# An attention and mixture-of-experts block: the rewritten pipeline, with the blur on TensorE and the experts' first products in plain float32 on two row halves

**Profiler page.** One profiled execution on the slowest core, in us unless ns is written; L12 is line 12 of the kernel. 1 busy time (PEld: TensorE's weight loads), 2 busy tenths in 40 slices (PEclk: granted clock), 3 DMA queues, 4 the chain that ended last, 5 costly groups with the idle time before them and its releaser, 6 DMA issues.

```text
span 195.3 us, 2813 instructions
## 1 busy us (share of the span) xinstructions
PE 151.7 (78%) x674; PEld 85.0 (44%) x674; DVE 146.3 (75%) x522; ACT 101.2 (52%) x177; POOL 83.2 (43%) x85
## 2 busy tenths in 40 slices
PE   0095907992779988967999899989999749959942
PEld 0033504951554636443745465464464436422401
DVE  6694889799999999799655967977886584372531
ACT  0201903514493687566538876876885854441420
POOL 8354492079914725563520460253253244005270
PEclk9999995768585999999759999999999985975995
DMA  4995690330004500660271048019009205605401
GB/s 124 180 228 90 177 237 14 109 107 0 0 2 103 115 2 8 128 114 0 71 152 27 0 90 155 0 42 202 0 3 196 49 3 126 119 3 146 86 10 27
DMA packets 16629, 15.86 MB, mean 81 GB/s; under 512 B 6946, under 2 KB 11552, under 8 KB 16618
## 3 DMA queue, kind: packets, MB, share of 16 engines
q1 hardware_dynamic: 15626, 14.81, 33.6%
q0 software_dynamic: 368, 0.82, 2.8%
q10 hardware_dynamic: 624, 0.10, 0.4%
HBM read 12.73 MB, written 1.18 MB: 71 GB/s over the span
## 4 chain that ended last, share of the span: by engine, by line
DVE 22%; PE 22%; DMA 13%; issue 9%; SPq 1%; POOLq 1%; POOL 1%; DVEq 0%
DMA w_bc<-w_dram 11%; PE expert L894 6%; PE hidden L882 5%; DVE yw L632 4%; PE hidden L883 3%; DVE which L740 2%; DMA w_dram<-w_t 2%; PE values L1027 2%; PE small L987 2%; DVE w_sb L765 2%; DVE split L676 2%; PE mixed L1006 2%; DVE gap L738 1%; DVE best L733 1%; DVE xh L843 1%
## 5 line engine op out<-in xcount | busy, mean ns | idle before, releaser
L498 ACT ACTIVATE g_sb<-hidden,b_f 128x512 f32<-128x512 f32 x64 | 41.4, 684 | 34.6 <-PE hidden L883 34.4
L894 PE MATMUL expert<-g_sb,w_sb 128*64 128x512 f32 x128 | 38.2, 678 | 1.7 <-DVE yw L632 1.6
L882 PE MATMUL hidden<-x2t,w_hi 128*128 128x512 f32 x64 | 32.2, 503 | 0.1
L632 DVE SCALAR_TENSOR_TENSOR yw<-expert,b_sb,w_bc 128x512 f32<-128x512 f32 x32 | 23.7, 746 | 10.3 <-PE expert L894 5.3
L450 POOL TENSOR_TENSOR y<-yw 128x512 f32<-128x512 f32 x8 | 10.2, 1273 | 48.1 <-DVE yw L632 48.1
L883 PE MATMUL hidden<-x2t,w_lo 128*128 128x512 f32 x64 | 27.6, 431 | 0.0
L901 PE MATMUL expert<-mask,ident 128*128 128x512 bf16 x48 | 15.2, 473 | 9.7 <-DVE y_all L860 9.7
L882 PEld LDWEIGHTS hidden<-x2t,w_hi 128*128 128x128 f32 x64 | 13.3, 209 | 20.0 <-issue 15.8
L905 PE MATMUL turned<-ident,split 128*128 128x128 f32 x64 | 11.4, 305 | 13.6 <-DVE split L680 13.6
L453 POOL TENSOR_TENSOR y<-y,yw 128x512 f32<-128x512 f32 x8 | 10.3, 1291 | 14.8 <-DVE yw L632 14.8
L905 PEld LDWEIGHTS turned<-ident,split 128*128 128x128 f32 x64 | 7.3, 150 | 21.1 <-DVE split L680 16.3
(11 more groups left out here) (111 smaller groups left out, 308.1 us busy)
## 6 DMA issues: line engine op xcount, KB each, us to landing
w_bc<-w_dram SPq DMA_DIRECT2D x16, 512.0 KB, 6.0
x_sb<-in_x SPq DMA_DIRECT2D x3, 672.0 KB, 6.8
y_all<-y_all SPq DMA_DIRECT2D x6, 224.0 KB, 2.7
out<-h_all SPq DMA_DIRECT2D x8, 128.0 KB, 3.0
w_sb<-in_L_ffn_W POOLq DMA_DIRECT2D x3, 256.0 KB, 5.2
x_sb<-in_x SPq DMA_DIRECT2D x1, 560.0 KB
x_sb<-in_x SPq DMA_DIRECT2D x1, 336.0 KB, 5.5
x_sb<-in_x SPq DMA_DIRECT2D x3, 90.0 KB, 7.7
```

The lines of the kernel that those rows point to most:

```text
L498: nc.scalar.activation(g_sb[e][:], hidden[e % 2][:], ACT.Gelu, bias=b1_f[:, e:e + 1]).then_inc(g_ready, 1)
L632: V.scalar_tensor_tensor(out=yw[p][:], in0=expert[p % 2][:], scalar=b2_sb[:, p:p + 1], in1=w_bc[c.parity][:, p], op0=ALU.add, op1=ALU.mult ...
L882: MM(hidden[e % 2][:], w1_hi[:, e], x2, start=True, stop=False)
L894: last = MM(expert[p % 2][half * C:(half + 1) * C], w2_sb[:, e], g_sb[e][:], start=True, stop=True)
```

**Old kernel.**

| what | value |
|---|---|
| measured, median of 3 | 196.96 us (194.42 to 197.12) |
| span of the profiled execution | 195.3 us |
| TensorE busy | 151.7 us, 78% |
| VectorE busy | 146.3 us, 75% |
| ScalarE busy | 101.2 us, 52% |
| GpSimd busy | 83.2 us, 43% |
| chain that ended last | VectorE 22%, TensorE 22%, DMA 13%, issue 9% |

**Task.**

```python
def reference(x, taps, Wq, bq, Wk, bk, Wv, bv, gamma, beta, Wr, br, W1, b1, W2, b2):
    h = max_pool(conv3(max_pool(x, 2, 1), taps), 2, 2)      # (32, 128, 64)
    xn = layernorm(h)
    Q, K, V = xn @ Wq + bq, xn @ Wk + bk, xn @ Wv + bv
    attn = causal(Q @ K.T / 8)
    h = h + softmax(attn) @ V
    xn = layernorm(layernorm(h)) * gamma + beta
    logits = xn @ Wr + br                                   # 8 experts
    w = one_hot(top_k(logits, 2)) weighted by softmax(top_vals)
    for e in range(8):
        y += (gelu(xn @ W1[e] + b1[e]) @ W2[e] + b2[e]) * w[e]
    return h + y
```

**Patch.** The pipeline is written anew: it has no loop, and closing a tile reaches into a fifth stage (the output sum and the store). Four parts differ in substance. The layer-normed activations are no longer split: each stands twice, on both halves of the partitions, in plain float32, and even experts' first products use the lower row half of TensorE's array, odd ones' the upper. The logits are one plain float32 product per sequence, and Q, K and V come from weights laid out in two diagonal blocks. The blur is a product with three banded matrices on TensorE, with its two outputs met by a maximum. And the order within a step differs: VectorE now makes w_t after the attention's closing and the second layer norm.

```diff
-                MM(hidden[e % 2][:], w1_hi[:, e], x2, start=True, stop=False)
-                MM(hidden[e % 2][:], w1_lo[:, e], x2, start=False, stop=True).then_inc(hidden_done, 1)
+                if E * r + e >= 2:
+                    pe.wait_ge(g_ready, E * r + e - 1)
+                half = slice(e % 2 * C, (e % 2 + 1) * C)
+                MM(hidden[e % 2][:], w1_g[half, e // 2], x2t[r % 2][half], start=True, stop=True).then_inc(hidden_done, 1)
...
+                MM(even[:, 0:width], blur[:, 0], y_odd, start=True, stop=False)
+                MM(even[:, 0:width], blur[:, 1], y_even, start=False, stop=True).then_inc(z_done, 1)
+                MM(odd[:, 0:width], blur[:, 2], y_even, start=True, stop=False)
+                MM(odd[:, 0:width], blur[:, 1], y_odd, start=False, stop=True).then_inc(z_done, 1)
...
+                    MM(scores[:, 0, 0:2 * T], wqkv[:, 0], x1t[:], start=True, stop=True)
+                    MM(scores[:, 0, 2 * T:4 * T], wqkv[:, 1], x1t[:], start=True, stop=True).then_inc(qk_done, 1)
```

More of the change, by code:

```diff
@@ L34 @@
 P = 128
[L35 to L75, removed]
 def audio_tower(nc, x, taps, wq, bq, wk, bk, wv, bv, gamma, beta, wr, br, w1, b1, w2, b2, out, w_dram):
@@ L319, in _ @@
[L319 to L334, removed]
@@ L346, in step @@
[L346 to L352, removed]
-                    sp.wait_ge(w_spilled[c.parity], c.turns(16))
+            load_group(0)
+            sp.dma_start(x_sb[T - 1:T, :, 0:2], rows[T - 1:T]).then_inc(x_ends, 16)
@@ new lines, in _ @@
+            sp.dma_start(x_sb[T - 1:T, :, 2], rows[T - 1:T, :, 1]).then_inc(x_ends, 16)
+            for g in range(1, len(GROUPS)):
+                load_group(g)
+            def step(k):
+                r, o = k - 2, k - 4
+                if live(o):
+                    sp.wait_ge(o_ready, o + 1)
+                    sp.dma_start(out[J * o:J * (o + 1)].rearrange("j t c -> t j c"),
+                                 batches(h2_all, o)).then_inc(stored, 16)
+                if live(r):
+                    i, turns = r % 2, r // 2 + 1
+                    sp.wait_ge(w_t_ready, r + 1)
+                    sp.dma_start(w_dram[i].rearrange("(a t) -> a t", t=T), w_t[:]).then_inc(w_spilled[i], 16)
+                    sp.wait_ge(w_spilled[i], 16 * turns)
@@ L368, in _ @@
-            pipeline(sp, TILES, step)
+                            w_bc[i][half * C:(half + 1) * C],
+                            w_dram[i].rearrange("(p h t) -> h p t", h=2, t=N)[half].unsqueeze(0).to_broadcast([C, PAIRS, N]),
+                        ).then_inc(w_spread[i], 16)
+            for k in range(STEPS):
+                step(k)
             sp.wait_ge(stored, 16 * TILES)
@@ L477, in _, with turn_spread_1 @@
+            def turn_spread_1(n):
+                pool.wait_ge(ve1_ready, n + 1)
+                nc.gpsimd.tensor_tensor(rstd1[:], ve1[:], minus_half[:], ALU.pow).then_inc(rstd1_ready, 1)
+            turn_spread_1(0)
+            for half in range(2):
+                pool.dma_start(w1_sb[half * C:(half + 1) * C],
+                               w1.rearrange("(q s) c h -> s c q h", s=2)[half]).then_inc(ffn_main_in, 16)
             pool.dma_start(b1_sb[:], b1.rearrange("e h -> h e")).then_inc(ffn_main_in, 16)
@@ L488, in _ @@
             for half in halves:
-                act.dma_start(wqk[half, 0:DK], wq).then_inc(attn_in, 16)
-                act.dma_start(wqk[half, DK:2 * DK], wk).then_inc(attn_in, 16)
-                act.dma_start(wv_sb[half], wv).then_inc(attn_in, 16)
-            def gelu(c, e):
-                act.wait_ge(hidden_done, c.count(E, e + 1))
-                if not c.has_before(1) and e == 0:
-                    act.wait_ge(bias_ready, 1)
-                if c.has_before(1):
-                    act.wait_ge(expert_done, c.count(PAIRS, e // 2 + 1, back=1))
-                nc.scalar.activation(g_sb[e][:], hidden[e % 2][:], ACT.Gelu, bias=b1_f[:, e:e + 1]).then_inc(g_ready, 1)
@@ new lines, in _, with copy_even @@
+                for i, w in enumerate((wq, wk, wv)):
+                    act.dma_start(wqkv[half, i, half], w).then_inc(attn_in, 16)
+            for half in halves:
+                act.dma_start(bq_sb[half], bq.unsqueeze(1)).then_inc(attn_in, 16)
+                act.dma_start(bk_sb[half], bk.unsqueeze(1)).then_inc(attn_in, 16)
+            act.dma_start(bv_sb[:], bv.unsqueeze(0).to_broadcast([P, C])).then_inc(attn_in, 16)
+            def copy_even(g):
+                lo, hi = GROUPS[g]
+                width = (hi - lo) * C
+                even = (hidden, expert, hidden, expert, expert)[g][0]
+                act.wait_ge(z_done, 2 * g + 1)
+                if g >= 2:
+                    act.wait_ge(h_ready, g - 1)
+                nc.scalar.activation(z_even[g % 2][:, 0:width], even[:, 0:width], ACT.Copy).then_inc(z_even_ready, 1)
@@ L578, in step @@
-                if peeled == 1:
-                    multiply_terms(4)
-                if route:
-                    for e in range(4, EARLY):
-                        gelu(route, e)
-            pipeline(act, TILES, step)
+                    nc.scalar.activation(w1_g[:], w1_sb[:], ACT.Identity, scale=gamma_sb[:]).then_inc(ffn_w_ready, 1)
+                if k < 2:
+                    copy_even(k + 2)
+                if live(r):
+                    gelu(r, 0)
+                    gelu(r, 1)
+                    act.wait_ge(gap_ready, r + 1)
+                    nc.scalar.activation(tanh_gap[:], gap[:], ACT.Tanh, scale=0.5).then_inc(tanh_ready, 1)
+                    for e in range(2, E):
+                        gelu(r, e)
+                        if k == 2 and e == 3:
+                            copy_even(4)
@@ L586, in _ @@
+            copy_even(0)
+            for k in range(STEPS):
+                step(k)
         @block.vector
@@ new lines, in pool_z, with moments_1 @@
+                odd = (hidden, expert, hidden, expert, expert)[g][1]
+                dve.wait_ge(z_done, 2 * g + 2)
+                dve.wait_ge(z_even_ready, g + 1)
+                V.tensor_tensor(h_all[:, lo:hi].rearrange("p b c -> p (b c)"), odd[:, 0:width], z_even[g % 2][:, 0:width],
+                                ALU.max).then_inc(h_ready, 1)
+            def moments_1(n):
+                dve.wait_ge(h_ready, GROUP_OF[n] + 1)
+                for j in range(J):
+                    last = V.bn_stats(stats1[:, j], h_all[:, J * n + j])
@@ new lines, in moments_1, with normalise_1 @@
+                dve.wait_ge(mom1_ready, n + 1)
+                V.tensor_scalar(ve1[:], mom1[:, :, 1], EPS, None, ALU.add).then_inc(ve1_ready, 1)
+            def normalise_1(n):
+                dve.wait_ge(rstd1_ready, n + 1)
+                if n >= 1:
+                    dve.wait_ge(x1_turned, n)
+                for j in range(J):
+                    last = V.tensor_scalar(xh1[:, j % 2, j // 2], h_all[:, J * n + j], mom1[:, j, 0:1], rstd1[:, j:j + 1],
+                                           ALU.subtract, ALU.mult)
+                last.then_inc(xh1_ready, 1)
@@ new lines, in combine @@
+            def combine(d, q):
+                dve.wait_ge(expert_done, PAIRS * d + q + 1)
+                if q == 0:
+                    dve.wait_ge(w_spread[d % 2], 32 * (d // 2 + 1))
+                V.scalar_tensor_tensor(out=yw[q][:], in0=expert[q % 2][:], scalar=b2_sb[:, q:q + 1],
+                                       in1=w_bc[d % 2][:, q], op0=ALU.add, op1=ALU.mult).then_inc(yw_ready, 1)
+            logits = mixed[:].rearrange("p (j c) -> p j c", j=J)
+            pair_halves = mixed[:].rearrange("p (j s c) -> p j s c", j=J, s=2)
@@ L767, in step @@
-                if peeled == 2:
-                    add_terms(3)
-                if close and not routing_first:
-                    combine(close, 3)
-                if route:
-                    c = route
-                    dve.wait_ge(w_turned, c.count())
-                    if c.has_before(1):
-                        dve.wait_ge(w_spilled[1 - c.parity], c.turns(16, back=1))
-                    V.tensor_copy(w_t[:], turned[0:E * J, 0:T]).then_inc(w_t_ready, 1)
-                if close and routing_first:
-                    for p in range(PAIRS):
-                        combine(close, p)
@@ new lines, in step @@
+                if live(d):
+                    combine(d, 2)
+                if live(t):
+                    dve.wait_ge(rstd2_ready, t + 1)
+                    if t >= 1:
+                        dve.wait_ge(x2_turned, t)
+                    for j in range(J):
+                        last = V.tensor_scalar(xh2[:, j], h2_all[:, J * t + j].unsqueeze(1).to_broadcast([P, 2, C]), mom2[:, j, 0:1], rstd2[:, j:j + 1],
+                                               ALU.subtract, ALU.mult)
+                    last.then_inc(xh2_ready, 1)
@@ L863, in _ @@
+            pool_pairs(0)
             pool_pairs(1)
             pool_z(0)
-            moments_of_group(0)
-            pipeline(dve, TILES, step)
+            moments_1(0)
```

(149 more changed lines are left out.)

835 lines of the change are left out of this document (268 added, 567 removed).

**After the run.** The edit cost 5.7% of the run time.

The changed kernel takes 205.95 us (median of 4 runs, 204.92 to 208.52) against 196.38 us for the kernel before (median of 4): a ratio of 1.057, with a 95% interval from 1.046 to 1.068. It is slower. The profiled executions have spans of 203.1 and 195.3 us. Runs more than 1.5% above the fastest of their kernel are left out of the ratios, but not out of the medians.

What follows compares the result with a forecast made beforehand. The prediction took the loop through the routing weights (w_t, DRAM, spread, first combine) to bound steady tiles. Head 51.5, intervals 123 and tail 20.5 gave a 195 us span; it predicted 195.5 us measured, between 184 and 209.

Steps and rivals of the forecast that it cites:

- the loop through the routing weights: Steady tiles: VectorE's w_t, DRAM, spread back, first combine, next w_t; said to set the pace, about 18 us a tile.
- the sum over the intervals: Between first and last w_t: six intervals of about 18 us and one of 15, 123 us against 116.4.
- The verdict on the products: Experts' first products on TensorE: little gain by itself, a pair 1.01 us in plain float32 against 0.92 us.
- The rival that the prediction named: Row halves each wait for their gelu: 3 us more per tile, about 207 us; slower by over 2% had 0.32.
- The head: Start up to first w_t: blur moves to TensorE, first logits at 42 us instead of 50.1, w_t at 51.5.
- The tail: From the last w_t to the end: keeps its shape, 20.9 us before, 20.5 us in the forecast sum.

**Why the prediction was wrong.**

The kernel became 5.7% slower; forecast was no change, at 195.5 us, with a range up to 209 that held the 205.95. Main cause of the measured outcome: the interval between two tiles grew from 16.6 to 18.3 us on average, 11.9 us over seven intervals, and two things hold it there. One is the new order, in which w_t and the last combine come late. The other is the plain float32 first products, which ScalarE's gelus wait for. Four kernels of the new pipeline show both, by what they changed and measured (median, and in brackets the ratio to the kernel before beside it):

| | plain float32 products | one float32r pass |
|---|---|---|
| the new order | 206.0 us (1.057) | 202.4 us (1.030) |
| the order of before put back whole | 204.7 us (1.046) | 193.4 us (0.998) |

With both undone the kernel takes as long as the kernel before (0.993 to 1.004). Shorter products gain in either order, 5 us by the ratios in the new one and 9 in the old. The order gains 6 us beside short products; alone it gains 2 us, which is less than the noise (1.028 to 1.064 against 1.046 to 1.068).

The profiled executions show where these gains lie. From the second w_t to the last, six intervals, the changed kernel takes 107.9 us, with one pass 103.5, with the order put back 104.3, with both 99.8, and the kernel before 98.9. There the two gains, 4.4 and 3.6 us, simply add up to 8.2. What hides the order's gain in the total is the start: up to the second w_t that execution took 80.0 us instead of 75.3, with a granted clock of 0.57 to 0.69 in three stretches that together are 23 of the 31 us from the first w_t (in the changed kernel 0.66 in 5 of 20 us). This is one execution of each kernel.

That the order can cost this much is shown by the kernel before with nothing but w_t copied 3 us later: 214.3 instead of 194.6 us. That the products can is shown by the kernel before with only them exchanged: 209.5 instead of 194.6 us, though 7.2 of the 10.7 us between the spans fell in its tail, at half the clock, and four of its eight products stand alone, which none does in the changed kernel. One float32r pass is less work than the two passes of the kernel before, so the right column bounds what the products hold and is not the change's own addition.

Point by point:

- The length of the loop through the routing weights was forecast rightly. The prediction had 9.1 us from w_t to the first combine and 8.5 to 9 us from there to w_t, 18 us a tile; measured were 9.3 and 8.8, 18.1 us. It named the attention's closing and the second layer norm between the two. But this loop is not the only thing that holds a tile: with w_t and the last two combines put back to earlier places (204.2 us) no first combine waited for the weights between the second w_t and the sixth, and these intervals were still 18.3 to 19.9 us.
- The step that failed is that this one loop sets the pace of every tile, and with it the sum over the intervals: six of 18 us and one of 15, 123 us. Measured were 20.4, 18.1, 19.7, 18.1, 19.6, 17.3 and 15.1, 128.3 us. The 5.3 us missing lie in the three long ones. In the first, VectorE waited 3.97 us for the logits' product. The other two start with TensorE at 1.2 GHz instead of 2.4 (granted clock 0.50; the second product of experts 0 and 1 took 1.97 us at 98.15 and 1.08 us at 117.84), and the logits came late again: VectorE waited 2.1 us for them in the one, and in the other the first combine followed them without a wait for the weights. In the interval with the 2.1 us the spread also left 1.3 us later than usual, and the combine waited 0.76 us for it. The prediction had no term for a second path or for the clock.
- The verdict on the products, that TensorE gains or loses little, held for the array alone. A pair on two row halves takes 1.03 us, as was said from the pair on two column halves (1.01). With the products exchanged in the kernel before, a pair took 1.06 us and one product alone 1.05. The Trainium skill's page "TensorE: Matmul & The Clock Gate", Part 3, says that tiles in different row groups run at once; by that rule the trace agrees. But two of four pairs took 1.7 and 1.4 us, since the second product waits for a gelu to free its bank. By the same view TensorE spends 5.2 us a tile on these products where it spent 5.0; the prediction's 0.92 us a pair would be 3.7, as it counts only the step from one pass to the next. What grew is the wait for one product, from 0.71 us to about 1.05, and ScalarE's gelus waited 2.15, 1.02 and 0.60 us for TensorE in one tile.
- The rival that the prediction named, row halves that do not run at once because each waits for its gelu, 207 us, was half right: two pairs of four did that. Its size came out right by luck. It put 3 us more a tile on TensorE, where 0.2 were measured, and took a single product as 0.85 us, where 1.05 were measured.
- The head gained, but less: the first logits at 44.6 us, where 42 was forecast, and w_t at 54.9 instead of 51.5. Of these 3.4 us, 2.6 lie ahead of the logits, and no run shows why. Behind them w_t came after 10.3 us, where 9 to 10 were forecast; it waited 3.79 us for TensorE, whose order puts a blur group's four products ahead of the turn of w.
- The tail was right: 19.9 us measured, 20.5 forecast.

Not settled is how the 9.6 us between the two medians split between order and products. Both are long enough to hold the step. That the change's own products add to it because each is ready later is argued from 0.71 and 1.05 us and not shown: no run has the two float32r passes of the kernel before in the new order.

**What to carry to other kernels.**

In a tuned pipeline several paths through a step can have nearly the same length, so a total may show little when one cause is undone (1.3 or 3.6 us by the medians here) and much when both are (12.6 us). Compare the executions stretch by stretch before you call two causes entangled: in six steady intervals the same two gains, 3.6 and 4.4 us, just added up, and the total hid one of them behind a slower start. Write down every instruction that waits within 1 us of the loop's own before you price a new order or a dearer product, and test two suspects in all four combinations. A product that costs the array as much as another can still be dearer when something must wait for its end: count the time until the first consumer can start, not only the array's time.

**What the runs showed of the hardware.**

- A GpSimd add holds up some VectorE instructions for most of its 1.27 us. The four tensor_scalars of xh2 took 3.00 us beside two GpSimd adds, 2.06 beside one, and 1.11 beside none; in the kernel before, gap (128 x 4) had a median of 1.06 us where its start met an add, and in the changed one 0.16. The new order did not remove this collision, it moved it from gap to xh2; with the order of before put back in the new pipeline it fell on w_sb (128 x 32), 1.25 us instead of 0.21. The Trainium skill, "SBUF — State Buffer", section "Who interferes with whom", says that a tensor_scalar in a two-port mode and a GpSimd instruction exclude each other for whole instructions. The rows of xh2 agree with it, 0.95 us more for each add that ran beside; they do not show which mode its instructions used.
- Less work on TensorE went with a lower clock. With the first products cut to one pass, the mean granted clock of the profiled execution fell from 0.91 to 0.84 in the new order, and from 0.92 to 0.84 with the order put back; in both kernels with one pass most steps hold products at half speed (1.98 us instead of 1.08 for the same second product).
- A single product in plain float32 on one row half (64 x 128 weights, 512 columns) costs TensorE 1.05 us at full clock, and a pair on both halves 1.06; at a granted clock of 0.50 the single one took 2.07.
